# Subtracting the head maximum of a softmax: a VectorE pass over the scores instead of a rounded, transposed maximum added by matrix multiplications

### What does this kernel compute?

```python
def xattn(x, context, Wq, Wk, Wv, Wo):          # 16 heads, SCALE = 64 ** -0.5
    q = (x @ Wq).reshape(B, N, HEADS, DIM_HEAD)
    k = (context @ Wk).reshape(B, M, HEADS, DIM_HEAD)
    v = (context @ Wv).reshape(B, M, HEADS, DIM_HEAD)
    sim = jnp.einsum('bihd,bjhd->bhij', q, k) * SCALE
    attn = jax.nn.softmax(sim, axis=-1)
    out = jnp.einsum('bhij,bjhd->bihd', attn, v)
    return out.reshape(B, N, INNER) @ Wo

def ffn(x, router_w, expert_weights):
    logits = jnp.einsum('bsh,eh->bse', x, router_w)
    rw = jax.nn.softmax(logits, axis=-1).reshape(T, E)
    vals, idx = jax.lax.top_k(rw, 2)
    w_masked = jnp.zeros_like(rw).at[jnp.arange(T)[:, None], idx].set(vals)
    # sum over the experts e of (x * w_masked[:, e]) @ W_e

x = x + xattn(layernorm(x), ctx, Wq, Wk, Wv, Wo)
x = x + ffn(layernorm(x), router_w, expert_weights)
```

### What was edited?

VectorE reads `sim` once more, adds the negated head maximum, broadcast over the 64 keys, and writes the result to `prob` in SBUF. ScalarE takes the exponentials in place in `prob`. The two rounding operations on VectorE, the transpose, the two multiplications with `sel`, ScalarE's copy of the transposed maximum, and the load and rounding of `sel` are gone. The scores of the next tile wait for VectorE's pass instead of for the exponentials. The order of the other operations is as before.

```diff
@@ -317,28 +306,11 @@
                     mm = nc.tensor.matmul(sim[:, w], xin_lo[:, i, :], g_hi[:, b, w], start=False, stop=True)
                 mm.then_inc(sim_ready, 1)
 
-            def turn_max(i):
-                pe.wait_ge(nmax_ready, i + 1)
-                if i == 0:
-                    pe.wait_ge(ld["ident"], 16)
-                if i >= 2:
-                    pe.wait_ge(logits_copied, i - 1)
-                nc.tensor.transpose(maxT_ps, nmax_hl[:, i % 2, :].bitcast(F32), ident[:, :]).then_inc(nmaxT_ready, 1)
-
-            def subtract_max(i):
-
-                pe.wait_ge(nmaxT_copied, i + 1)
-                if i == 0:
-                    pe.wait_ge(sel_ready, 1)
-                for s in range(2):
-                    w = slice(s * BANK, (s + 1) * BANK)
-                    mm = nc.tensor.matmul(sim[:, w], nmaxT[:, i % 2, :], sel[:, w], start=False, stop=True,
-                                          skip_group_check=True)
-                mm.then_inc(shifted, 1)
-
             def turn_attn(i, half):
                 if half == 0:
                     pe.wait_ge(norm_done, i + 1)
+                if i == 0:
+                    pe.wait_ge(ld["ident"], 16)
                 if 2 * i + half >= 1:
                     pe.wait_ge(attnT_copied, 2 * i + half)
                 for q in range(4):
...
@@ -351,6 +323,7 @@
                 pe.wait_ge(attnT_copied, 2 * i + 2)
                 if i:
                     pe.wait_ge(x1_done, i)
+                    pe.wait_ge(logits_copied, i)
                 if i % TB == 0:
                     pe.wait_ge(fill_act, filled("U", i // TB))
                 for c in range(C):
...
@@ -360,8 +333,6 @@
 
             def turn_xn(i):
                 pe.wait_ge(xn_ready, i + 1)
-                if i + 1 < NT:
-                    pe.wait_ge(nmaxT_copied, i + 2)
                 if i:
                     pe.wait_ge(logits_copied, i)
                 nc.tensor.transpose(xnT_ps, xn[:, i % 2, :], ident[:, :]).then_inc(xnT_ready, 1)
...
@@ -474,12 +439,8 @@
                 slot(i, 2)
                 if tile1:
                     turn_attn(i - 1, 1)
-                if tile0:
-                    turn_max(i)
                 slot(i, 3)
                 slot(i, 4)
-                if tile0:
-                    subtract_max(i)
                 if tile1:
                     attend(i - 1)
                 slot(i, 5)
...
@@ -521,16 +482,13 @@
                 nc.vector.tensor_reduce(nmax[:, i % 2, :], sim[:, :].rearrange("p (h k) -> p h k", h=H),
                                         AX.X, ALU.max, negate=True).then_inc(nmax_done, 1)
 
-            def max_hi(i):
+            def shift(i):
                 dve.wait_ge(nmax_done, i + 1)
                 if i >= 2:
-                    dve.wait_ge(nmaxT_ready, i - 1)
-                nc.vector.tensor_copy(nmax_hl[:, i % 2, 0:H], nmax[:, i % 2, :]).then_inc(nmax_hi_done, 1)
-
-            def max_lo(i):
-                dve.wait_ge(nmax_hi_done, i + 1)
-                nc.vector.tensor_tensor(nmax_hl[:, i % 2, H:2 * H], nmax[:, i % 2, :],
-                                        nmax_hl[:, i % 2, 0:H].bitcast(F32), ALU.subtract).then_inc(nmax_ready, 1)
+                    dve.wait_ge(attnT_ready, 2 * (i - 1))
+                nc.vector.tensor_tensor(prob[:, i % 2, :, :], sim[:, :].rearrange("p (h k) -> p h k", h=H),
+                                        nmax[:, i % 2, :].unsqueeze(2).broadcast_to([P, H, M]),
+                                        ALU.add).then_inc(shifted, 1)
 
             def sum_of(i):
                 dve.wait_ge(exp_done, i + 1)
...
@@ -750,10 +705,8 @@
                     max_of(i)
                 slot(i, 1, 0)
                 if tile0:
-                    max_hi(i)
+                    shift(i)
                 slot(i, 1, 1)
-                if tile0:
-                    max_lo(i)
                 if tile2:
                     rest_xt(i - 2)
                 slot(i, 1, 2)
...
@@ -811,19 +764,10 @@
                 nc.scalar.activation(xin_hi[:, 4 * q:4 * q + 4, :], xin_t[:, 4 * q:4 * q + 4, :],
                                      ACT.Copy).then_inc(xin_hi_ready, 1)
 
-            def copy_maxT(i):
-                act.wait_ge(nmaxT_ready, i + 1)
-                if i >= 2:
-                    act.wait_ge(shifted, i - 1)
-                nc.scalar.activation(nmaxT[:, i % 2, :], maxT_ps, ACT.Copy).then_inc(nmaxT_copied, 1)
-
             def exponentials(i):
                 act.wait_ge(shifted, i + 1)
                 act.wait_ge(rstd1_ready, i // 4 + 1)
-                if i >= 2:
-                    act.wait_ge(attnT_ready, 2 * (i - 1))
-                nc.scalar.activation(prob[:, i % 2, :, :], sim[:, :].rearrange("p (h k) -> p h k", h=H),
-                                     ACT.Exp, scale=rstd1[:, i:i + 1]).then_inc(exp_done, 1)
+                nc.scalar.activation(prob[:, i % 2, :, :], prob[:, i % 2, :, :], ACT.Exp, scale=rstd1[:, i:i + 1]).then_inc(exp_done, 1)
 
             def copy_attnT(i, half):
                 act.wait_ge(attnT_ready, 2 * i + half + 1)
...
@@ -909,11 +853,8 @@
                     slot(0, 3)
                     slot(0, 4)
                     slot(0, 5)
-                    act.wait_ge(ld["sel"], 16)
-                    nc.scalar.activation(sel[:, :], sel_in[:, :], ACT.Copy).then_inc(sel_ready, 1)
                     slot(0, 6)
                     slot(0, 7)
-                    copy_maxT(0)
                     continue
                 if i == 1:
                     slot(1, 0)
```

More of the change, by code:

```diff
@@ L62, in filled, with build @@
     return FILLS.index((what, b, 1)) + 1
-def build(nc, x, xT, ctxT, wk, wqT, wv, wo, rwT, we, ident_d, sel_d, iota_d, out):
+def build(nc, x, xT, ctxT, wk, wqT, wv, wo, rwT, we, ident_d, iota_d, out):
     with ExitStack() as ctx:
@@ L84, in build @@
         ident = sb("ident", [P, P])
-        sel_in = sb("sel_in", [2 * H, H * M])
-        sel = sb("sel", [2 * H, H * M], F32R)
         iota = sb("iota", [P, E])
@@ L104, in build @@
         nmax = sb("nmax", [P, 2, H])
-        nmax_hl = sb("nmax_hl", [P, 2, 2 * H], F32R)
-        nmaxT = sb("nmaxT", [2 * H, 2, P], F32R)
         prob = sb("prob", [P, 2, H, M])
@@ L143, in build @@
             for n in ("attn_ps", "misc_ps", *(f"slot{n}_ps" for n in range(FB)))]
-        maxT_ps = misc_ps[0:2 * H, 0:P]
         xnT_ps = misc_ps[:, P:2 * P]
@@ L147, in build @@
         logits_ps = misc_ps[:, 3 * P:3 * P + E]
-        ld = {n: sem(f"ld_{n}") for n in ("ctx", "wk0", "wk1", "wq0", "wq1", "x0", "x1", "xT0", "xT1", "ident", "sel",
+        ld = {n: sem(f"ld_{n}") for n in ("ctx", "wk0", "wk1", "wq0", "wq1", "x0", "x1", "xT0", "xT1", "ident",
                                           "iota", "wv", "wo", "rw", "we0", "we1", "we2", "we3")}
@@ L154, in build @@
         zeros_ready = sem("zeros_ready")
-        sel_ready = sem("sel_ready")
         fill_ready = sem("fill_ready")
@@ L170, in build @@
         nmax_done = sem("nmax_done")
[L171 to L174, removed]
         shifted = sem("shifted")
@@ L252, in _ @@
             sp.dma_start(ident[:, :], ident_d).then_inc(ld["ident"], 16)
-            sp.dma_start(sel_in[:, :], sel_d).then_inc(ld["sel"], 16)
             sp.dma_start(xin_t[:, 4:8, :], xT[:, 4:8, :]).then_inc(ld["xT1"], 16)
@@ L307, in scores @@
                 if i:
-                    pe.wait_ge(exp_done, i)
+                    pe.wait_ge(shifted, i)
                 if i % TB == 0:
@@ L426, in _ @@
                     slot(0, 7)
-                    turn_max(0)
                     continue
@@ L430, in _ @@
                     slot(1, 0)
-                    subtract_max(0)
                     slot(1, 1)
@@ L437, in _ @@
                     turn_attn(0, 0)
-                    turn_max(1)
                     slot(1, 5)
                     turn_attn(0, 1)
-                    subtract_max(1)
                     slot(1, 6)
@@ L456, in _ @@
                     turn_attn(1, 1)
-                    turn_max(2)
                     slot(2, 5)
-                    subtract_max(2)
                     attend(1)
@@ L693, in _ @@
                     max_of(0)
-                    max_hi(0)
-                    max_lo(0)
+                    shift(0)
                     continue
@@ L703, in _ @@
                     max_of(1)
-                    max_hi(1)
-                    max_lo(1)
+                    shift(1)
                     slot(1, 3, 0)
@@ L724, in _ @@
                     max_of(2)
-                    max_hi(2)
-                    max_lo(2)
+                    shift(2)
                     rest_xt(0)
@@ L925, in _ @@
                     copy_attnT(0, 0)
-                    copy_maxT(1)
                     slot(1, 5)
@@ L943, in _ @@
                     copy_attnT(1, 1)
-                    copy_maxT(2)
                     slot(2, 5)
@@ L960, in _ @@
                     copy_attnT(i - 1, 1)
-                if tile0:
```

(2 more changed lines are left out.)

### What did one profiled run look like?

The page is one execution under the profiler, slowest core; times in us unless marked ns, Lnnn a source line. Parts: engine busy times, 40 slices in busy tenths (PEclk is TensorE's granted clock), DMA queues, the critical chain, the costliest instruction groups (busy, mean ns, idle before and its releaser), DMA issues.

```text
span 139.1 us, 2370 instructions
## 1 busy us (share of the span) xinstructions
PE 121.7 (87%) x704; PEld 99.5 (72%) x704; DVE 122.7 (88%) x334; ACT 77.9 (56%) x229; POOL 80.2 (58%) x79
## 2 busy tenths in 40 slices
PE   7939999999899856999899899989989789797891
PEld 7939989798789545687596678658667468575780
DVE  5686839998968998699999999999999997999994
ACT  4133774765484263554773874477387459386660
POOL 8824003266910984149809845980984598569560
PEclk9986999999999996899999999999999999999999
DMA  3999920000000000000000000000000000000000
GB/s 111 256 389 322 420 119 0 0 0 0 7 0 0 0 2 0 0 5 0 19 0 0 0 26 0 0 19 2 2 0 24 0 0 21 0 0 0 19 24 21
DMA packets 3805, 6.28 MB, mean 45 GB/s; under 512 B 688, under 2 KB 1968, under 8 KB 3792
## 3 DMA queue, kind: packets, MB, share of 16 engines
q1 hardware_dynamic: 3648, 5.87, 12.8%
q10 hardware_dynamic: 144, 0.26, 0.5%
HBM read 5.60 MB, written 0.52 MB: 44 GB/s over the span
## 4 chain that ended last, share of the span: by engine, by line
DVE 51%; PE 25%; issue 15%; DMA 4%; ACT 2%; POOL 1%; SPq 1%; DVEq 0%
DVE acc L638 14%; PE slot_ps L302 9%; DVE psum_h L537 5%; DVE xn L565 5%; DMA wq_sb<-in_wqT 4%; DVE m L593 4%; PE slot_ps L396 3%; PE slot_ps L398 3%; PE slot_ps L397 3%; DVE we_hi L676 2%; DVE nmax L521 2%; DVE nmax_hl L532 2%; PE sim L335 2%; ACT prob L825 2%; DVE nmax_hl L528 1%
## 5 line engine op out<-in xcount | busy, mean ns | idle before, releaser
L638 DVE SCALAR_TENSOR_TENSOR acc<-slot_ps,wt,acc 128x128 f32<-128x128 f32 x112 | 33.7, 336 | 0.7 <-PE slot_ps L398 0.6
L396 PE MATMUL slot_ps<-we_hi,xt_hi 128*128 128x512 f32 x64 | 28.1, 439 | 1.4 <-DVE acc L638 1.4
L398 PE MATMUL slot_ps<-we_hi,xt_lo 128*128 128x512 f32 x64 | 25.7, 401 | 0.0
L397 PE MATMUL slot_ps<-we_lo,xt_hi 128*128 128x512 f32 x64 | 25.5, 399 | 0.0
L875 ACT ACTIVATE wv_sb<-slot_ps,wt 128x128 f32<-128x128 f32 x64 | 18.3, 377 | 6.5 <-PE slot_ps L398 6.4
L998 POOL TENSOR_TENSOR prob<-prob,rsum_h 128x1024 f32<-128x1024 f32 x8 | 15.2, 1904 | 10.4 <-DVE rsum_h L543 10.4
L1004 POOL TENSOR_TENSOR rstd<-ve,mhalf 128x1 f32<-128x1 f32 x8 | 4.8, 596 | 26.9 <-DVE ve L559 26.9
L875 ACT ACTIVATE wk_sb<-slot_ps,wt 128x128 f32<-128x128 f32 x64 | 18.0, 372 | 2.1 <-issue 1.8
L1024 POOL TENSOR_TENSOR pacc<-pacc,wv_sb 128x512 f32<-128x512 f32 x14 | 18.0, 1284 | 1.1
L357 PEld LDWEIGHTS misc_ps<-u_sb,at 128*128 128x128 f32 x128 | 15.0, 192 | 2.4 <-issue 2.3
L357 PE MATMUL misc_ps<-u_sb,at 128*128 128x128 f32 x128 | 16.2, 280 | 0.0
(11 more groups left out here) (90 smaller groups left out, 251.4 us busy)
## 6 DMA issues: line engine op xcount, KB each, us to landing
we_sb<-in_we SPq DMA_DIRECT2D x4, 512.0 KB, 8.2
wq_sb<-in_wqT SPq DMA_DIRECT2D x2, 256.0 KB, 4.5
x<-in_xT SPq DMA_DIRECT2D x2, 256.0 KB, 6.7
x_in<-in_x SPq DMA_DIRECT2D x2, 256.0 KB, 7.0
wv_sb<-in_wv SPq DMA_DIRECT2D x1, 512.0 KB, 7.1
wo_sb<-in_wo SPq DMA_DIRECT2D x1, 512.0 KB, 8.4
out<-x_in SPq DMA_DIRECT2D x8, 64.0 KB, 1.6
wk_sb<-in_wk ACTq DMA_DIRECT2D x1, 256.0 KB, 3.4
```

The costliest lines, as they stand in the source:

```text
L396: nc.tensor.matmul(o, xt_hi[:, j % 2, :], we_hi[:, w], start=True, stop=False)
L397: nc.tensor.matmul(o, xt_hi[:, j % 2, :], we_lo[:, w], start=False, stop=False)
L398: nc.tensor.matmul(o, xt_lo[:, j % 2, :], we_hi[:, w], start=False, stop=True).then_inc(ffn_ready, 1)
L638: ins = nc.vector.scalar_tensor_tensor(chain, y, w, before, ALU.mult, ALU.add)
```

### How fast was the old version?

| | before |
|---|---|
| median of 3 runs | 140.87 us (138.43 to 142.52) |
| span of the profiled execution | 139.1 us |
| VectorE busy | 122.7 us (88%) |
| TensorE busy | 121.7 us (87%) |
| GpSimd busy | 80.2 us (58%) |
| ScalarE busy | 77.9 us (56%) |
| chain that ended last | VectorE 51%, TensorE 25%, issue 15%, DMA 4%, ScalarE 2%, GpSimd 1% |

### What was predicted before the run?

VectorE was taken to bound the kernel from about 50 us on, without idle time. 1.2 us less in the ramp and 0.7 us less in the full steps made 1.9 us less: 139.0 us, range 136.3 to 142.8 us.

### Faster or slower?

The kernel now needs 2.2% more time.

| | before | after |
|---|---|---|
| median | 140.36 us (138.43 to 142.52, 4 runs) | 142.28 us (141.71 to 142.93, 4 runs) |
| span of the profiled execution | 139.1 us | 140.6 us |
| mean granted TensorE clock in it, of 2.4 GHz | 0.975 | 0.963 |
| VectorE busy | 122.7 us | 124.6 us |
| TensorE busy | 121.7 us | 115.5 us |

The ratio of after to before is 1.0218, with a 95% interval of 1.013 to 1.0305: slower, though the interval does not settle whether by more than 2%. Such a ratio leaves out the runs more than 1.5% above the fastest of their kernel in the same session, and low granted clocks make many of those, so the medians, spreads and clocks given beside it are over all runs. The two medians are 1.4% apart.

What follows compares the result with a forecast made beforehand.

Steps and rivals of the forecast that it cites:

- the ramp: Steps 1 to 3: 2.7 us gained between maximum and exponentials, against three VectorE passes 0.5 us longer each; 1.2 us less.
- the full steps: Five steps after the first three: VectorE's added time hidden by less waiting at the mask; 0 to 0.25 us less each, 0.7 together.
- The failed step: From about 50 us on: VectorE bounds the kernel, its steps following without idle time and the chain of waits running through it.
- the shorter way from the maximum to the exponentials: Steps 1 to 3: the detour through TensorE goes; about 0.9 us in step 1, 1.8 us in steps 2 and 3.
- three longer passes: Steps 1 to 3: VectorE's new pass minus the removed cast and subtraction costs 0.5 us more in each.
- The 1.8 us in which the sums waited in steps 2 and 3: Steps 2 and 3: sums waited for exponentials held up by the two removed multiplications; all 1.8 us should go.
- The pass: VectorE, each tile: the added pass over 1024 columns should take 1.2 to 1.35 us.
- the mask over both experts: VectorE, full steps: 32 columns taking 1.33 us, ending with a GpSimd addition started beside it; later arrival would wait less.
- The slack: Full steps: GpSimd's addition ends up to 0.27 us earlier, and VectorE arriving 0.4 us later waits less instead of delaying the step.

### Why the forecast of 139.0 us missed: the clock of step 8, and gains that came out smaller

The forecast was 1.9 us less than before: 1.2 us from the ramp and 0.7 us from the full steps. The kernel came out at 142.28 us, 1.9 us more than the 140.36 us before. In the two profiled executions the span grew by 1.50 us: 2.07 us less up to the end of step 3, 0.74 us more over the four full steps 4 to 7, 2.85 us more in step 8, and 0.02 us less in the rest. Steps are taken from one start of `xn`, VectorE's normalised rows, to the next.

**The main cause** of the slower time is a stretch that the forecast left out, step 8, the first without scores. The changed kernel lets TensorE wait 3.2 us for VectorE's `xn` there, where before it waited 1.6 us. Late in this wait the granted clock falls from 2.4 to 1.2 GHz, and it stays there until 116.6 us. The stretch took 12.97 us for 10.12 us before. The price was shown at equal waits: in two profiled runs of the changed kernel with extra work in the full steps 4 to 7 only, TensorE waited the same 3.2 us, kept the full clock, and the stretch took 10.18 us both times. With the wait of step 8 filled by twelve useless multiplications the kernel took 139.97 us (10 runs, none over 141.42 us).

**How often** is open, and so is which part of the waiting makes the clock fall. The unchanged new kernel, run again, gave 138.02, 139.19, 142.62 and 143.19 us, with mean clocks of 0.987, 0.974, 0.964 and 0.952, and was no slower in the median than before in that session (140.91 us and 141.09 us). The kernel with extra work in steps 4 to 7 had a median of 142.20 us in its four timed runs, so that work does not keep the clock up either. Over the eight runs of the changed kernel as it is six had a clock of 0.964 or less and took 141.7 us or more; of the 20 later runs of the kernel before, four had such a clock. The medians of all runs are 142.28 us (8 runs) and 140.88 us (24 runs), 1.0% apart. So the 2% of the first comparison are not a fixed cost of the change. Only two profiles of it, one of each kind, show in which step the clock fell.

**The failed step** is the premise that from about 50 us on VectorE bounds the kernel without idle time, so that TensorE's lost work could be taken as a gain or as nothing. In step 8 it does not hold: VectorE was busy for 9.08 of 10.20 us there before, and at half clock it waited for TensorE's products, 2.9 us at `acc` and 1.2 us at the residual. The forecast left out that an engine that is relieved waits longer, and that TensorE can come out of a wait with a lower clock for the work behind it. TensorE's busy time fell by 6.2 us. Its waits for `xn` rose from 4.2 to 14.7 us, while 5.2 us of waits for the rounded maximum went. The Trainium skill, "TensorE: Matmul & The Clock Gate", section "What's actually happening", says that the gate follows how busy the array has been and that its phase is not tied to the kernel's start, so that the same kernel can differ from run to run. The two profiles of the changed kernel, low in step 8 in one and in step 7 in the other, agree with it.

**The clock is not the whole miss.** It cost 2.8 us in step 8, and a low clock of the kernel before in step 3, 1.5 us (below), was not there after. By an estimate from these two prices and the 1.50 us between the spans, the change without them would have cost 0.2 us, where the forecast had 1.9 us less. The rest of the miss is the gain of the ramp and that of the full steps.

**Where the low clock falls decides its price.** In step 8 it cost 2.8 us. In full steps, where VectorE was busy for 12.26 of 12.29 us, low clocks in steps 5 and 7 of one run left 12.15 and 12.17 us, a little less than 12.30 us at full clock. In a run with VectorE's pass doubled a low clock in step 7 cost 0.84 us. In step 3 of the kernel before it cost 1.51 us.

**The ramp** was put at 1.2 us less: 2.7 us for the shorter way from the maximum to the exponentials against 1.5 us for three longer passes. The profiles show 2.07 us less up to the end of step 3, for another reason. With the gap of TensorE in step 3 filled, the kernel without the change ran step 3 in 14.19 us instead of 15.70 us; in all it took 138.68 us for 140.88 us. So 1.51 us of the 2.07 us were a low clock that is absent from step 3 of the changed kernel, and that the number looked better than the forecast is luck. The change itself gave 0.56 us net, less than half of the forecast. The 1.8 us in which the sums waited in steps 2 and 3 went almost whole, as forecast (0.3 us are left), and only 0.2 us of them were the clock. Most of what they gave in step 3 was lost at the subtraction that makes `xt_lo`: a GpSimd addition, no longer held up by ScalarE, starts 2.1 us earlier in the step, and `xt_lo` beside it takes 1.13 us instead of 0.28 us.

**The pass** was sized well: 1.21 us for a forecast of 1.2 to 1.35 us.

**The full steps** were put at 0 to 0.25 us less each, because a VectorE that comes later to the mask over both experts would wait less beside GpSimd's addition. The slack is real: with the pass done twice, 1.13 us more work, each of the steps 4 to 6 grew by 0.08 us. The addition also ends 0.2 us earlier in the step, as forecast (8.1 us behind the start of `xn` instead of 8.3 us). But at the size of this change the step went from 12.11 to 12.30 us, +0.74 us over four. The forecast saw one of the two masks. VectorE now reaches the first one 0.07 us behind the start of the addition, and that mask ends with the addition, 1.25 us for 0.43 us; one product and the second mask, 0.4 us together, then still follow, where in the kernel before both masks were done when the addition ended. The Trainium skill, "GPSIMD Engine Reference", section "1. Specifications", says that GpSimd shares its SBUF interfaces with VectorE, with contention for VectorE instructions in a 2-port mode or with two SBUF inputs. The trace agrees for the second mask, which has two inputs in SBUF and took 1.33 us beside the addition and 0.24 us otherwise, and for the new pass, with the scores from PSUM, which kept 1.21 us in all eight tiles. The first mask has one such tensor and stretches too; no run shows in which mode it works.

### What carries over to other kernels?

When work is taken from TensorE, look in the waits for the gaps that become longer, and at who bounds the stretch behind each: a gap in front of a stretch that TensorE bounds at half clock can cost more than the work was worth, here 2.85 us. Filling it with useless multiplications is a remedy; here it left the stretch 0.8 us above its time at full clock. Where VectorE shares its time with GpSimd, follow every operation near a GpSimd one, and not only the longest: here the long time moved from the second mask to the first, and in step 3 onto `xt_lo`. Read any gain or loss against the clock row of both profiles first, since a low clock that moves from one stage to another looks like an effect of the code that changed there. And time a kernel with such gaps more than four times, with the granted clock of each run beside its time.

### What the hardware did that was not expected

- The same program had runs of 138.02 and 143.19 us, 3.7% apart, with mean granted clocks of 0.987 and 0.952. The kernel before with the gap of its step 3 filled had clocks of 0.988 to 1.000 and 138.04 to 139.15 us.
- A low clock can help: with it in step 7 that step took 11.90 us instead of 12.30 us, TensorE came later to step 8, waited 1.6 us instead of 3.2 us, and the run was 3.2 us shorter in span than the one with the low clock in step 8 (137.4 and 140.6 us). Why the step itself was shorter is not shown.
- 1.13 us more work on a VectorE that was busy for the whole step cost 0.08 us in each of the steps 4 to 6, because an operation of 32 columns shrank from 1.25 to 0.29 us. Busy time of VectorE beside GpSimd can include such stretching.
